# Gated cross-attention on one core: the first group reordered, the warm-up fed from constants, the last half squared on VectorE

**Trace summary.** One profiled execution on the slowest core, in us unless ns is written; L12 is line 12 of the kernel. 1 busy time (PEld: TensorE's weight loads), 2 busy tenths in 40 slices (PEclk: granted clock), 3 DMA queues, 4 the chain that ended last, 5 costly groups with the idle time before them and its releaser, 6 DMA issues.

```text
span 270.3 us, 3832 instructions
## 1 busy us (share of the span) xinstructions
PE 261.5 (97%) x1276; PEld 219.6 (81%) x1276; DVE 211.3 (78%) x360; ACT 124.0 (46%) x282; POOL 30.3 (11%) x71
## 2 busy tenths in 40 slices
PE   8999999979999999999999999999999999999991
PEld 4888888858888888888888888888888888888891
DVE  3888988896968968887868968887878969577564
ACT  4785634553454434534544525535444533433222
POOL 1000001101112100201112101121112011111120
PEclk9999999979999999999999999999999999999999
DMA  6998942405723084403833076221633051211002
GB/s 217 410 417 292 367 161 74 159 5 209 297 79 116 39 322 185 131 26 120 349 116 116 20 273 249 76 79 77 233 106 126 2 205 68 78 41 78 39 39 78
DMA packets 15997, 41.07 MB, mean 152 GB/s; under 512 B 1776, under 2 KB 5616, under 8 KB 14064
## 3 DMA queue, kind: packets, MB, share of 16 engines
q1 hardware_dynamic: 15840, 40.77, 40.7%
q10 hardware_dynamic: 144, 0.13, 0.1%
HBM read 30.67 MB, written 10.22 MB: 151 GB/s over the span
## 4 chain that ended last, share of the span: by engine, by line
PE 85%; DVE 6%; issue 3%; DMA 2%; ACT 2%; SPq 1%; POOL 0%; POOLq 0%; DVEq 0%
PE ps_gate L753 14%; PE ps_gate L752 14%; PE ps_gate L754 14%; PE ps_ctx L752 5%; PE ps_ctx L753 5%; PE ps_ctx L754 5%; PE ps L759 5%; PE ps L752 5%; PE ps L758 5%; PE ps L753 5%; PE ps L754 5%; PE ps_gate L910 1%; DVE scores L516 1%; PE ps L789 1%; SPq L191 1%
## 5 line engine op out<-in xcount | busy, mean ns | idle before, releaser
L752 PE MATMUL ps_gate<-wx_hi,xt_hi 128*128 128x512 f32 (+1 forms) x128 | 49.6, 388 | 0.0
L753 PE MATMUL ps_gate<-wx_lo,xt_hi 128*128 128x512 f32 (+1 forms) x128 | 49.6, 387 | 0.0
L754 PE MATMUL ps_gate<-wx_hi,xt_lo 128*128 128x512 f32 (+1 forms) x128 | 49.4, 386 | 0.0
L349 ACT ACTIVATE row<-row 128x512 f32<-128x512 f32 x31 | 19.6, 631 | 48.5 <-DVE row L563 48.5
L343 ACT ACTIVATE squares<-row 128x512 bf16<-128x512 f32 x31 | 19.5, 630 | 34.5 <-DVE row L577 34.5
L274 POOL TENSOR_TENSOR safe_sq<-mean_sq,eps 128x1 f32<-128x1 f32 x31 | 9.5, 308 | 229.3 <-ACT squares L343 229.3
L570 DVE SCALAR_TENSOR_TENSOR row<-row,ps_ctx 128x512 f32<-128x512 f32 x31 | 21.2, 685 | 15.4 <-ACT row L349 15.4
L563 DVE TENSOR_TENSOR row<-ps_gate,bias 128x512 f32<-128x512 f32 x31 | 21.2, 683 | 13.0 <-PE ps_gate L754 12.2
L754 PEld LDWEIGHTS ps_gate<-wx_hi,xt_lo 128*128 128x128 f32 x128 | 24.0, 188 | 5.0
L752 PEld LDWEIGHTS ps_gate<-wx_hi,xt_hi 128*128 128x128 f32 x128 | 24.1, 188 | 4.5
L753 PEld LDWEIGHTS ps_gate<-wx_lo,xt_hi 128*128 128x128 f32 x128 | 24.1, 188 | 4.3
(11 more groups left out here) (112 smaller groups left out, 528.3 us busy)
## 6 DMA issues: line engine op xcount, KB each, us to landing
x_rows<-x_dram SPq DMA_DIRECT2D x8, 1024.0 KB, 5.1
out_dram<-result SPq DMA_DIRECT2D x31, 256.0 KB, 2.1
xt_raw<-x_t_dram SPq DMA_DIRECT2D x7, 1024.0 KB, 8.4
mt_raw<-mem_t_dram SPq DMA_DIRECT2D x8, 512.0 KB, 7.7
m_raw<-mem_dram SPq DMA_DIRECT2D x8, 512.0 KB, 3.4
blocks_dram<-spare SPq DMA_DIRECT2D x7, 256.0 KB, 2.0
spare<-blocks_dram SPq DMA_DIRECT2D x28, 64.0 KB, 2.0
x_rows<-head_dram SPq DMA_DIRECT2D x4, 384.0 KB, 5.1
```

What stands on the lines that cost most here:

```text
L349: act.activation(row[:, b % 2], row[:, b % 2], ACT.Tanh, scale=0.5).then_inc(tanh_done, 1)
L752: pe.matmul(dst, left[0], right[0], start=first, stop=False)
L753: pe.matmul(dst, left[0], right[1], start=False, stop=False)
L754: return pe.matmul(dst, left[1], right[0], start=False, stop=end)
```

**Old kernel.**

- time, median of 3 runs: 271.5 us (270.42 to 272.16)
- profiled execution: its own time: 272.23 us
- profiled execution: its span: 270.3 us
- TensorE busy (matmul): 261.5 us, 97%
- VectorE busy: 211.3 us, 78%
- ScalarE busy: 124.0 us, 46%
- GpSimd busy: 30.3 us, 11%
- chain that ended last, by engine: PE 85%, DVE 6%, issue 3%, DMA 2%, ACT 2%
- mean granted TensorE clock: 0.991

**Task.**

```python
memory_proj = einsum('bme,de->bmd', memory, W_mem)
scores = einsum('bnd,bmd->bnm', hidden_states, memory_proj) / sqrt(D)
attn = softmax(scores, axis=-1)
memory_context = einsum('bnm,bmd->bnd', attn, memory_proj)
gate_input = concatenate([hidden_states, memory_context], axis=-1)
gate = sigmoid(einsum('bnf,df->bnd', gate_input, W_gate) + b_gate)
fused = hidden_states + gate * memory_context
out = fused * rsqrt(mean(fused ** 2, axis=-1) + EPS) * norm_w
```

**Modification.** In group 0, ScalarE splits slice 0 of group 2's x and the memory of group 1 ahead of the softmax of group 1, and the other three slices are spread between the tanhs and squares; the fourth slice (slice 3) moves from the beginning of `slots(1, 1)` to before `tanh(0, 3)`. VectorE takes slice 0 before `softmax_bias(1)`, slice 1 before `weigh(0, 1)`, the memory before `finish(0, 0)`, slice 2 before `weigh(0, 2)`. The warm-up is nine products on a constant of ones that is there from the preamble; the zeroed tile is gone. In the last batch, ScalarE squares only the first half; VectorE squares and sums the second half in one instruction that starts from the first half's sum plus EPS, then multiplies both halves by the gain. VectorE scales the first half and ScalarE the second, which ScalarE then stores.

```diff
-WARM_UP = 8
+WARM_UP = 9
...
-            def slots(g, p, loads=None, last=False, split=True):
+            def slots(g, p, loads=None, second=False, last=False, split=True):
...
-                if not last:
+                if not (second or last):
                     split_xt(g + 1, 1 - p, GB - 1, loads[0])
...
             split_q(1)
+            split_xt(2, 0, 0, 1)
+            split_m(1)
             softmax(1)
             tanh(0, 0)
+            split_xt(2, 0, 1, 1)
             square(0, 0)
-            split_xt(2, 0, 0, 1)
             tanh(0, 1)
             square(0, 1)
-            split_xt(2, 0, 1, 1)
-            split_m(1)
+            split_xt(2, 0, 2, 1)
+            tanh(0, 2)
             split_at(1)
-            tanh(0, 2)
-            split_xt(2, 0, 2, 1)
             square(0, 2)
+            split_xt(2, 0, 3, 1)
             tanh(0, 3)
-            slots(1, 1, loads=(1, 2))
+            slots(1, 1, loads=(1, 2), second=True)
...
-            for h, cols in enumerate(HALVES):
-                square_half(h, cols)
-            act.wait_ge(out_done, B + 1)
+            square_half(HALVES[0])
+            act.wait_ge(last_rms_done, 1)
+            act.wait_ge(scaled_done, 2)
+            act.mul(result[:, GB - 1, HALVES[1]], result[:, GB - 1, HALVES[1]], last_inv[:, :]).then_inc(last_half_done, 1)
+            act.wait_ge(last_half_done, 1)
             act.dma_start(out[NG - 1][:, GB - 1, HALVES[1]], result[:, GB - 1, HALVES[1]]).then_inc(stored[GB - 1], 16)
...
+                dve.wait_ge(sq_done, B)
+                dve.tensor_scalar(half_eps[:, :], half_sq[:, :], EPS, None, ALU.add).then_inc(half_eps_done, 1)
+                dve.wait_ge(fused_done, B + 1)
+                dve.wait_ge(half_eps_done, 1)
+                dve.tensor_tensor_reduce(out=squares[:, 1, HALVES[1]], in0=row[:, 1, HALVES[1]], in1=row[:, 1, HALVES[1]],
+                                         scale=1.0 / D, scalar=half_eps[:, :], op0=ALU.mult, op1=ALU.add,
+                                         accum_out=last_sq[:, :]).then_inc(last_sq_done, 1)
                 dve.wait_ge(stored[b], 16 * (NG - 1))
                 for h, cols in enumerate(HALVES):
-                    dve.wait_ge(fused_done, B + h)
                     dve.tensor_tensor(result[:, b, cols], row[:, 1, cols], gain[:, cols], ALU.mult).then_inc(scaled_done, 1)
-                    if h == 0:
-                        dve.wait_ge(sq_done, B)
-                        dve.tensor_scalar(half_eps[:, :], half_sq[:, 0:1], EPS, None, ALU.add).then_inc(half_eps_done, 1)
-                dve.wait_ge(sq_done, B + 1)
-                dve.wait_ge(half_eps_done, 1)
-                dve.tensor_tensor(last_sq[:, :], half_eps[:, :], half_sq[:, 1:2], ALU.add).then_inc(last_sq_done, 1)
                 dve.wait_ge(last_rms_done, 1)
-                dve.wait_ge(scaled_done, 2)
-                for cols in HALVES:
-                    dve.tensor_scalar(result[:, b, cols], result[:, b, cols], last_inv[:, :], None,
-                                      ALU.mult).then_inc(out_done, 1)
+                dve.wait_ge(scaled_done, 1)
+                dve.tensor_scalar(result[:, b, HALVES[0]], result[:, b, HALVES[0]], last_inv[:, :], None,
+                                  ALU.mult).then_inc(out_done, 1)
...
                 split_a(0, 2)
+                split_xt(2, 0, 0)
                 softmax_bias(1)
...
                 add_bias(0, 1, reuse=False)
-                split_xt(2, 0, 0)
+                split_xt(2, 0, 1)
                 weigh(0, 1)
                 fuse(0, 1, 0, 1)
+                split_m(1)
                 finish(0, 0, stores=False)
                 add_bias(0, 2)
-                split_m(1)
-                split_at(1)
-                split_xt(2, 0, 1)
+                split_xt(2, 0, 2)
                 weigh(0, 2)
                 fuse(0, 2, 0, 1)
+                split_at(1)
                 finish(0, 1, stores=False)
-                split_xt(2, 0, 2)
                 add_bias(0, 3)
                 weigh(0, 3)
...
-            dve.memset(warm[:, :], 0.0).then_inc(warm_ready, 1)
...
-            pe.wait_ge(warm_ready, 1)
+            ones = nc.const_aps.tensor(1.0, (P, 512), BF16)
             for _ in range(WARM_UP):
-                pe.matmul(ps_gate[0][:, :], warm[:, 0:P], warm[:, :], start=True, stop=True)
+                pe.matmul(ps_gate[0][:, :], ones[:, 0:P], ones[:, :], start=True, stop=True)
```

More of the change, by code:

```diff
@@ L73, in gated_cross_attention @@
         ident = sb("ident", [P, P])
-        warm = sb("warm", [P, 512], BF16)
         xt_raw = sb("xt_raw", [P, 2, DC, GB, S])
@@ L95, in gated_cross_attention @@
         inv_rms = sb("inv_rms", [P, GB])
-        half_sq, half_eps = sb("half_sq", [P, 2]), sb("half_eps", [P, 1])
+        half_sq, half_eps = sb("half_sq", [P, 1]), sb("half_eps", [P, 1])
         last_sq, last_inv = sb("last_sq", [P, 1]), sb("last_inv", [P, 1])
@@ L154, in gated_cross_attention @@
         scaled_done, half_eps_done = sem("scaled_done"), sem("half_eps_done")
-        last_sq_done, last_rms_done = sem("last_sq_done"), sem("last_rms_done")
-        zeroed, constants, warm_ready = sem("zeroed"), sem("constants"), sem("warm_ready")
+        last_sq_done, last_rms_done, last_half_done = sem("last_sq_done"), sem("last_rms_done"), sem("last_half_done")
+        zeroed, constants = sem("zeroed"), sem("constants")
         block = ctx.enter_context(nc.Block())
@@ L387, in tanh_half, with square_half @@
                 act.activation(row[:, 1, cols], row[:, 1, cols], ACT.Tanh, scale=0.5).then_inc(tanh_done, 1)
-            def square_half(h, cols):
-                act.wait_ge(fused_done, B + h)
+            def square_half(cols):
+                act.wait_ge(fused_done, B)
                 act.activation(squares[:, 1, cols], row[:, 1, cols], ACT.Square, scale=SCALE,
-                               accum_out=half_sq[:, h:h + 1]).then_inc(sq_done, 1)
+                               accum_out=half_sq[:, :]).then_inc(sq_done, 1)
             def split_head(c):
```

**Effect.** The edit saved 0.83% of the run time.

| | before | after |
|---|---|---|
| time, median of 6 runs each | 270.91 us (270.42 to 272.16) | 269.04 us (268.68 to 269.59) |
| profiled execution: own time, span | 272.23, 270.3 us | 269.0, 267.1 us |
| mean granted TensorE clock | 0.991 | 0.998 |
| TensorE's waits ahead of the q and a stages of the first two groups | 1.9 us | none over 0.3 us |

The ratio of the times is 0.9917, 95% interval [0.9888, 0.9947]: faster by 0.8%, 1.9 us by the medians. The two profiles lie 3.2 us apart.

A forecast was written before the change was run, and what follows sets the result against it. TensorE was taken to bound the kernel nearly from end to end. 3.7 us (wait and half clock) + 0.2 (warm-up) + 0.3 (last batch) = 4.2 us, from 271.5 to 267.3 us, range 266.3 to 269.6.

The forecast's parts named there:

- The wait: Before the q stage of group 2: TensorE's 1.9 us of waiting for VectorE's sums and splits falls away whole.
- three idle times of VectorE: VectorE in group 0: 0.70 us before slice 0 of x, 0.87 before the memory, 0.70 before the last weighing, filled.
- The half clock: First nine q products after the wait: 0.43 us each instead of 0.23, about 1.8 us to be regained.
- The transposed weights: Before the a stage: their low parts come at about 50.1 us, just before TensorE wants them at 50.4 us.
- The likeliest case: Whole kernel: 4.2 us gained, to 267.3 us, with nothing giving the 3.7 us back later.
- the rival: Before the a stage: transposed low parts or memory late, TensorE idles, clock drops, time stays 272.0 us; no separate chance given.
- The warm-up: Kernel start: begins at about 0.9 us instead of 1.2; the earlier clock is worth about 0.2 us.
- The last batch: Kernel end: second square on VectorE, scaling halves side by side instead of in sequence (0.62 us), about 0.3 us gained.

**Why the prediction was right in direction, and where it missed.**

The time was forecast at 267.3 us, 4.2 us under the 271.5 us of the first three runs of before, and came out at 269.04 us, 1.9 us under the 270.91 us of all six. It lies in the range of 266.3 to 269.6 us, near its upper end, and at 0.8% it missed the "faster by over 1%" that had the chance of 0.84; "within 1%" had 0.13. The range was wide enough to hold it although less than half of the forecast gain was there, so that part is luck.

**Main cause.** The kernel is faster because TensorE no longer waits 1.9 us for VectorE's sums and splits ahead of the q stage of group 2. The new order of group 0 alone brought the kernel to 269.40 us, ratio to before 0.9932, 95% interval [0.9903, 0.9961]. With the change complete and only VectorE's lag put back by four idle reductions, TensorE waited 2.1 us there, the ratio to before was 1.0008 [0.9975, 1.004], and half of the executions lay above 272.6 us.

**The wait, right, with less to spare than forecast.** The prediction read that VectorE's idle times in group 0 can be filled and that the wait then falls away whole. The second sum of group 1, the last thing that TensorE waited for, starts at 54.53 us instead of 56.31, and TensorE enters the q stage without a pause. The sum was to end near 54.5 us and ended at 55.2: of three idle times of VectorE that the new order should fill, two are gone (0.70 and 0.87 us), but the 0.70 us ahead of the last weighing of group 0, where VectorE waits for ScalarE's tanh, are still there. That was still in time for the q stage, so it cost nothing.

**The half clock, counted in full: the step that failed.** The prediction added 1.8 us for nine q products at 0.43 instead of 0.23 us, as if each execution lost that. By the granted clock of the profile that showed it the loss was 1.70 us, and by the starts of the same products in a profile without it 1.56 us (3.94 against 2.38 us), so its size was nearly right, but it comes only in some executions. Of 31 executions of the kernel before, 17 lay at 271.97 to 272.84 us with a mean clock of 0.987 to 0.992, and 14 at 270.00 to 271.21 us with 0.993 to 0.999: an upper and a lower group. A second profile of the unchanged kernel, of the lower group, has the same wait of 1.9 us and then the full clock throughout. Eight products put into the kernel before that only filled the wait held all ten executions within 270.26 to 271.01 us. So the idle time is what lets the clock fall, and the clock does not fall each time. What decides between the two, no run shows. The Trainium skill (TensorE: Matmul & The Clock Gate, What's actually happening) says that the watching behind the clock is free-running and that "it doesn't reset when your kernel starts"; by that, equal programs can come out with and without the drop. The two profiles of one program fit that (granted clock 0.50 from 58 to 60 us in one, 1.00 in the other), without showing that this is the reason.

The profile that the prediction rested on was one execution of the upper group (272.23 us, above the highest of the three timed runs, 272.16), while five of the six timed runs of before lay at 271.5 us or below. The forecast time was counted from 271.5 us, the median of three runs, though the terms were those of that one slower execution. Against that profile the change gave 3.2 us of span, which is about 1.9 (wait) + 1.7 (clock) - 0.3 (wait for the transposed weights) - 0.1 (start). Against the lower-group profile of before it gave 268.9 - 267.1 = 1.8 us.

**The transposed weights, right in kind and missed by half a microsecond.** They were expected at 50.1 us, just before TensorE wants them at 50.4. VectorE started on them at 49.95 us instead of 49.33, behind a slice of x and a fusing, and was done near 50.6; TensorE lost 0.26 us, and 0.56 us with the new order of group 0 alone. The likeliest case had allowed nothing for it; the rival, in which such a wait lowers the clock and eats the gain, didn't come: the granted clock stayed at 1.00 from 50 to 64 us.

**The warm-up, +0.2 us expected: the clock can come earlier, the operands don't.** It starts at 0.8 us, but over eight profiles the first product after the first chunk of q starts at 6.58 to 7.11 us with the old warm-up and at 6.54 to 6.99 us with the new one. In two of the three profiles with the new one the last warm-up products already run at the full clock's step (nine products in 3.60 and 3.39 us, against 4.00 in the third), which none of five does with the old one. In both, TensorE then waited for high parts of x (0.20 and 0.51 us) and for a weight's low part (0.33 and 0.28 us), and in the first of them ScalarE's split, which VectorE's needs, had waited 0.70 us for a transfer. The old warm-up put back into the changed kernel did cost time, 269.48 against 269.04 us on another occasion, but at another place: VectorE idled 0.55 us ahead of the transposition of the attention weights, and TensorE waited 0.54 instead of 0.26 us for their low parts. The prediction had no such term.

**The last batch, +0.3 us expected, at most 0.1 found.** From the start of the last fusing to the end it takes 4.9 us before and after; ScalarE's last store is issued 2.46 us after it instead of 2.54. The square on VectorE takes 0.49 us and first waits for the first half's sum; GpSimd's root took 0.67 us instead of 0.55, and ScalarE's scaling 0.51 us where VectorE's half takes 0.35. The prediction had taken the two halves side by side as if both lasted what VectorE's does, and had put no duration to the square on VectorE.

With warm-up and last batch changed and the old order kept, the time was 270.91 us, ratio 0.9973 [0.994, 1.0006]. The executions again form two groups, with medians of 270.74 and 272.19 us against 270.46 and 272.35 us of the kernel before: that speaks against the half microsecond forecast for the two, from ten executions.

**What to carry to other kernels.**

Before a loss to the clock is priced from a profile, look whether the runs fall into groups, and which of them the profile is: here one term of 1.7 us was there in about half of the executions, and the median moved with the mix. TensorE's wait cost its own length in both groups, and a clock drop on top in one of them. When work is moved forward on an engine that feeds several others, the first thing that it delays (here the transposed weights, by 0.6 us) belongs in the sum.

**What the hardware showed that was not expected.**

- An idle time of TensorE of 1.9 us, after nearly unbroken work (busy for 50.0 of the 50.2 us ahead of it), was followed by the half level of the clock (1.2 GHz) in one profile and by the full level (2.4 GHz) in another of the same program. By times and mean clocks, 17 of 31 executions were of the first kind. The three profiles with the drop lose 1.70, 1.71 and 1.70 us of TensorE's work by the granted clock, whether it begins soon after TensorE resumes (in the kernel before, clock 0.76 in the first us of the q stage) or over 1 us later (with the old order in the changed kernel the q stage starts at 57.12 us and the clock is 1.00 until 58).
- With the warm-up begun 0.4 us earlier and one product longer, TensorE reached the full clock's step within the warm-up in two of three profiles, and with the old one in none of five. The first product after the first chunk of q did not come earlier than the spread of the old start (6.54 and 6.57 us in those two, 6.58 to 7.11 us in the five).
- GpSimd's root of one column at the very end took 0.66 or 0.67 us in all four profiles in which VectorE was multiplying two halves beside it and 0.55 us in all four in which VectorE stood idle; the profiler's spans on GpSimd are rough. That the one causes the other wasn't tried.
- With the new order and the old warm-up, VectorE stood idle for 0.55 us ahead of the transposition of the attention weights, with nothing in the program left to wait for, in two of two profiles; with the new warm-up in neither of two. A transfer of instructions (0.01 MB) falls near that place in all four, at 40.4 to 40.9 us, so it does not tell them apart. The cause is open.
